# Loading the token tiles of a linear-attention stage one by one instead of in pairs

**Profiler page.** One profiled execution on the slowest core, in us unless ns is written; L12 is line 12 of the kernel. 1 busy time (PEld: TensorE's weight loads), 2 busy tenths in 40 slices (PEclk: granted clock), 3 DMA queues, 4 the chain that ended last, 5 costly groups with the idle time before them and its releaser, 6 DMA issues.

```text
span 3429.2 us, 40262 instructions; the slowest of 8 cores (3400.5 to 3429.2 us)
## 1 busy us (share of the span) xinstructions
PE 2879.8 (84%) x16601; PEld 1471.0 (43%) x16601; DVE 237.0 (7%) x513; ACT 831.6 (24%) x950; POOL 217.7 (6%) x396
## 2 busy tenths in 40 slices
PE   4666188889999999999999928999999999999990
PEld 4555044444444444444444403444444444444440
DVE  1111311100000000000000022220000000000002
ACT  3444233332222222222222223330000000000002
POOL 1111011100000000000000000000000000000000
PEclk9777599999999999999999958999999999999995
DMA  6675355556666556666665533222222212222112
GB/s 92 111 114 87 110 110 111 111 104 124 123 124 123 124 115 126 124 122 124 124 123 118 125 104 105 93 92 86 74 74 74 80 68 74 80 80 74 68 62 92
DMA packets 88144, 347.13 MB, mean 101 GB/s; under 512 B 9880, under 2 KB 9952, under 8 KB 69536
## 3 DMA queue, kind: packets, MB, share of 16 engines
q0 software_dynamic: 63776, 218.72, 34.3%
q10 hardware_dynamic: 14976, 92.28, 6.5%
q1 hardware_dynamic: 9216, 33.56, 2.8%
HBM read 361.83 MB, written 109.05 MB: 137 GB/s over the span
## 4 chain that ended last, share of the span: by engine, by line
PE 74%; ACT 5%; DMA 4%; DVE 3%; issue 2%; SPq 0%; ACTq 0%; DVEq 0%; POOLq 0%
PE PA L606 29%; PE PB L606 28%; PE PT L570 4%; PE PA L510 3%; PE PA L518 3%; PE PB L518 3%; PE PB L510 3%; ACT WTB L581 2%; DMA X1R<-x 2%; ACT WTB L477 1%; DMA X1R<-x1s 1%; ACT TS L342 1%; DVE X1F L371 1%; DVE X1F L678 1%; DVE X1F L403 1%
## 5 line engine op out<-in xcount | busy, mean ns | idle before, releaser
L606 PE MATMUL PA<-HB,WTB 128*128 128x512 bf16 x2560 | 567.7, 382 | 11.5 <-DMA WTB<-w3t 5.8
L606 PE MATMUL PB<-HB,WTB 128*128 128x512 bf16 x2560 | 563.5, 380 | 0.0
L606 PE MATMUL PA<-GB,WTB 128*128 128x512 bf16 x2048 | 452.5, 381 | 5.8 <-DMA WTB<-h2t 5.8
L606 PE MATMUL PB<-GB,WTB 128*128 128x512 bf16 x2048 | 449.9, 379 | 0.0
L606 PEld LDWEIGHTS PA<-HB,WTB 128*128 128x128 bf16 x2560 | 249.8, 98 | 308.8 <-issue 19.8
L606 PEld LDWEIGHTS PB<-HB,WTB 128*128 128x128 bf16 x2560 | 249.3, 98 | 293.3 <-issue 1.4
L581 ACT COPY WTB<-PT 128x1024 bf16<-128x1024 bf16 x288 | 282.5, 1014 | 214.6 <-PE PT L570 209.1
L606 PEld LDWEIGHTS PA<-GB,WTB 128*128 128x128 bf16 x2048 | 199.5, 98 | 242.2 <-issue 9.8
L606 PEld LDWEIGHTS PB<-GB,WTB 128*128 128x128 bf16 x2048 | 199.2, 98 | 234.0
L570 PE MATMUL PT<-IDB,WSB 128*128 128x128 bf16 x2304 | 164.1, 219 | 104.5 <-ACT WTB L581 99.5
L570 PEld LDWEIGHTS PT<-IDB,WSB 128*128 128x128 bf16 x2304 | 142.0, 98 | 149.6 <-issue 116.3
(11 more groups left out here) (116 smaller groups left out, 1339.1 us busy)
## 6 DMA issues: line engine op xcount, KB each, us to landing
WSB<-h POOLq DMA_DIRECT2D x128, 512.0 KB, 6.6
XB<-x POOLq DMA_DIRECT2D x64, 512.0 KB, 6.1
h1t<-WTB ACTq DMA_DIRECT2D x32, 1024.0 KB, 8.6
h2t<-WTB ACTq DMA_DIRECT2D x32, 1024.0 KB, 8.6
WTB<-h1t POOLq DMA_DIRECT2D x32, 1024.0 KB, 5.1
WTB<-h2t POOLq DMA_DIRECT2D x32, 1024.0 KB, 5.1
WSB<-w POOLq DMA_DIRECT2D x64, 256.0 KB, 5.8
wt<-WTB ACTq DMA_DIRECT2D x32, 512.0 KB, 6.3
```

The costliest lines, as they stand in the source:

```text
L606: first=first, last=last, src_buf=src_buf: fi(t.matmul(PP[rp][:, g_i * 512:(g_i + 1) * 512], WTB[:, so * H + b * 1024 + j * 128: so * H + ...
```

**Timings so far.**

| what | before |
|---|---|
| times of two runs | 3418.67 us and 3701.89 us (median 3560.28) |
| the profiled execution: its time, and its span | 3430.71 us, 3429.2 us |
| spans of the 8 cores in it | 3400.5 to 3429.2 us |
| TensorE (PE) busy, whole span | 2879.8 us (84%) |
| loads XB<-x | 64 of 512.0 KB (bf16), median 6.1 us from issue to landing |
| transposes at L257 | first 28.3 us, last 329.9 us |
| granted TensorE clock, mean of the slowest core | 0.936 |

**Task.**

```python
Q = einsum('bne,de->bnd', x, wq); K = einsum('bne,de->bnd', x, wk); V = einsum('bne,de->bnd', x, wv)
energy  = einsum('bnd,bne->bde', K, V)            # 64 x 64, a sum over all tokens
context = einsum('bnd,bde->bne', Q, energy) * sqrt(3 / 64)
x = layernorm(x + einsum('bnd,ed->bne', context, wo))
h = silu(tlin(x, w1)) * tlin(x, w2)               # tlin: x @ w.T times a scale per output
h = gelu(tlin(h, h1)); h = gelu(tlin(h, h2))
x = layernorm(x + tlin(h, w3))
```

**Patch.** Before, one load brings two tiles of 128 tokens into two neighbouring slots of XB, and waits until the second tile of the pair that held these slots has been transposed; it counts on one of two semaphores. After, every tile has a load of its own into its slot, which waits until the tile four before it has been transposed, and counts on one of four semaphores. Rows of x, the bytes and the size of XB stay as they are.

```diff
         if t_i < NT:
             r4 = t_i % 4
             r2 = t_i % 2
-            if t_i % 2 == 0:
-                pr = (t_i // 2) % 2
-                if t_i >= 4:
-                    w('g', 't', xtp[t_i - 3])
-                em('g', lambda g, t_i=t_i, r4=r4, pr=pr: g.dma_start(
-                    out=XB[:, r4 * E:(r4 + 2) * E].rearrange(
-                        "p (a f) -> p a f", a=2),
-                    in_=x[t_i * 128:(t_i + 2) * 128, :].rearrange(
-                        "(a p) f -> p a f", p=128)).then_inc(SGP[pr], 16))
-                xb_dma[t_i] = xb_dma[t_i + 1] = inc(f'g{pr}', 16)
-            w('t', f'g{(t_i // 2) % 2}', xb_dma[t_i])
+            if t_i >= 4:
+                w('g', 't', xtp[t_i - 4])
+            em('g', lambda g, t_i=t_i, r4=r4: g.dma_start(
+                out=XB[:, r4 * E:(r4 + 1) * E],
+                in_=x[t_i * 128:(t_i + 1) * 128, :]).then_inc(SGP[r4], 16))
+            xb_dma[t_i] = inc(f'g{r4}', 16)
+            w('t', f'g{r4}', xb_dma[t_i])
             if t_i >= 2:
                 w('t', 's', xte[t_i - 2])
```

**Outcome.** Change in run time: -1.7%.

| what | before | after |
|---|---|---|
| median time, all runs | 3434.38 us (10 runs) | 3372.04 us (12 runs) |
| ratio, 95% interval | | 0.9833 [0.9817, 0.9849] |
| span of the profiled execution | 3429.2 us | 3367.4 us |
| loading stage, first to last transposes, slowest core | 301.6 us | 244.2 us |
| the same, median of 8 cores | 287.4 us | 239.4 us |

In some executions one die ran at a lower granted clock than the other; the ratio leaves them out, and without them the medians are 3425.04 us before (6 runs) and 3368.48 us after (7 runs), 56.6 us apart. By the ratio the kernel is faster by 1.67%.

A forecast was written before the change was run, and what follows sets the result against it. The prediction took load latency in the first stage as the limit, no engine being full: a 7.5 us turn of four slots, 2.36 to about 1.87 us a tile, saves 63 us from 3418.67, giving 3356 us, range 3315 to 3415.

The forecast's parts named there:

- forecast of 1.87 us a tile: Pace of the first (loading) stage after the change, forecast to fall from 2.36 to about 1.87 us a tile.
- wake-up: In a turn of the four slots, the wait before a load's issue; no size of its own was given.
- 0.53 us of issue: In a turn of the four slots, GpSimd's time to issue one single-tile load, 0.53 us.
- 5.9 us to landing: In a turn of the four slots, a load's time to land, 5.9 us, from weight loads of the same size.
- 1.0 us of transposes: In a turn of the four slots, TensorE's eight transposes of a tile, 1.01 us at the low clock.
- 7.5 us for four slots: The loading stage's whole slot turn, claimed to be 7.5 us, or 1.9 us a tile.
- The DMA engines' floor: Lower limit on the loading stage's pace from the DMA engines' share of 0.73: 1.7 us a tile.
- TensorE's floor: Lower limit on the loading stage's pace: 2.0 us a tile at low clock, 1.2 at high, mixed 1.6 to 1.8.
- The forecast's way to a slower kernel: Single-tile loads queue at about 2.9 us each, 128 times 0.5 us more, 3485 us; slower by over 2% 0.07.
- 63 us: Saving forecast for the loading stage: 128 tiles times 0.49 us; nearer 45 us if the clock stays low.
- The forecast time of 3356 us: Whole kernel after the change, from 3418.67 us less the stage's saving; range 3315 to 3415 us.
- starting point: The undisturbed time of the whole kernel before, 3418.67 us, from which the saving was taken.

**Why the prediction was right.**

**Main cause.** The kernel gained 1.67% (ratio 0.9833) because the four slots that hold tiles of x go round faster. A slot is asked for again as soon as its own tile has been transposed, and its tile can be used as soon as it has landed itself; before, both waited for a second tile. A turn (from a slot's being free to its being free again) read from the traces took 9.52 us before and 7.31 us after, and the medians over the stage of the slowest cores are 9.57 and 7.53. Per tile of the loading stage that is 2.24 us before and 1.87 us after on the median core, 48 us over 128 tiles; on the core that was slowest, the stage went from 301.6 to 244.2 us, and TensorE's wait for x at the transposes from 108.7 to 69.3 us. Two kernels show that it is the turn, and neither the size of a load nor full DMA engines: with room for eight tiles instead of four, single loads took 207.4 us for the stage on the slowest core (whole kernel 3340.6 us), and paired loads took 206.2 us (best time 3336.03 us). Had pairs been the fault, they would have stayed slow; had the DMA engines been full with four single slots, more room would have changed nothing.

**Both halves count.** With single loads that still went out two at a time, the stage took 263.9 us on the median core; with single loads sent one by one, but used only when both tiles of a pair were there, 270.5 us. Of 48.0 us the earlier use of a landed tile alone gives 23.5 and the earlier issue alone 16.9, each from one profiled execution.

**The forecast of 1.87 us a tile was right in its sum, and its terms were less good.** It added a wake-up, 0.53 us of issue, 5.9 us to landing and 1.0 us of transposes to 7.5 us for four slots; the median turn was 7.53 on the slowest core. The time to landing counts from the start of the issue, so the issue stood in the sum twice; but the wake-up, which got almost nothing, takes 0.54 us from the end of the transposes to the start of the load, and happens to fill the gap. The 5.9 us came from weight loads of the same size and was met exactly (median 5.9). That is partly luck, since it isn't a constant of the load: on the two slowest cores the fastest single load landed in 4.0 us and the fastest pair in 5.1, and with eight slots the median was 11.5. A term was missing: TensorE starts on a tile 0.24 us after it has landed (median). In exchange the transposes took 0.61 us at the high clock, in the turn shown, instead of 1.0. On fixed cost the Trainium skill (DMA: Bandwidth & Descriptors, "Anatomy of one DMA — SWDGE (gpsimd) path") gives about 2.0 us a load plus its bytes at 436 GB/s. By that a tile of 524288 bytes (as read, in f32) would take 3.2 us and a pair 4.4, an estimate from that page; the fastest loads in the traces took 4.0 and 5.1, so the step of 1.1 us from one tile to two agrees and the fixed part is larger here.

**The floors.** The DMA engines' floor was put at 1.7 us a tile, from a busy share of 0.73; with eight slots the stage ran at 1.62 us and a share of 1.05. So the share was a fair guess of the rate but a poor mark of being full: at 0.96 there were still 37 us to be had on the slowest core (244.2 to 207.4). TensorE's floor was put at 1.6 to 1.8 us by holding the granted clock at its mean of 0.72, and that step was wrong: the clock went along with the waits. On the slowest cores it was 0.78 over the stage before, where TensorE idled 98.8 us, 0.90 after (67.7 us idle), and 1.00 with eight single slots (50.9 us idle), where TensorE's work is 156.47 us, or 1.22 us a tile. The Trainium skill (TensorE: Matmul & The Clock Gate, "Part 1: The HAM clock gate") says that the throttled state is the default and that activity releases it; these three numbers are in line with that.

**How much of the gain is the clock's own isn't settled.** On the slowest core 26.3 of the 57.4 us are busy time saved by the higher clock, and 31.1 are idle time. A low clock and a long stage go together on the cores of both kernels. Before, the three cores at 0.78 to 0.79 took 294.0 to 301.6 us and the five at 0.80 to 0.83 took 281.4 to 287.7; after, the four at 0.88 to 0.90 took 240.1 to 244.2 us and the four at 0.93 to 0.94 took 233.7 to 238.6. The difference can be small after the change: core 0 (clock 0.88, 178.23 us busy) needed 240.1 us and core 3 (clock 0.94, 167.06 us busy) 238.6, so most of core 3's shorter work turned into waiting. Whether the clock lengthens the stage or the waits of a longer stage lower the clock isn't shown, since no run held the clock fixed.

**The price of the other side.** The forecast's way to a slower kernel, single loads queueing at 2.9 us each, didn't occur: loads overlap, about three in flight (5.9 us to landing at 1.87 us a tile), and GpSimd's further issues (64 of 0.713 us before, 128 of 0.537 after) delay none that the pace needs, as the kernel with eight single slots shows at 1.62 us a tile.

**The total.** 63 us were forecast, and the medians of all runs differ by 62.3 (3434.38 - 3372.04), but that closeness is luck. By the medians of the executions that the ratio counts, 3425.04 and 3368.48 us, the gain was 56.6 us and the forecast of it about 6 us too large. The forecast time of 3356 us lies some 12 us below 3368.48, half from the gain and half from its starting point: 3418.67 us, the lower of the two times then known, is the lowest of ten. The gain was reckoned from the slowest core's 2.36 us a tile to 1.87; that was the pace of the median core after, while the slowest took 1.91 (244.2 / 128). So on the slowest cores of the two profiled executions the stage gave 57.4 us instead of 63, and 5 us that no term of the forecast held came because the first tile could be used at 23.3 instead of 28.3 us.

**What to carry to other kernels.**

When an engine waits for loads and neither it nor the DMA engines are full, take one slot's turn from the timeline (freed, load starts, used, freed again) and divide it by the tiles in the ring: that is the pace (here 9.57 / 4 = 2.39 us and 7.53 / 4 = 1.88 by the median turn, against 2.36 and 1.91 measured on the same cores). Cut the turn by freeing and handing over each slot on its own, or, where there is room, add slots; here the larger ring gave 2.8 to 2.9%, with either form of load, against 1.67% from the finer grain in the same space. Don't call the DMA engines full by their busy share alone: see whether more in flight raises the bytes per second or only the time to landing.

**What the runs showed that was not expected.**

The DMA share went above 1 (1.05 in the stage with eight slots), and at 0.96 the engines still had 18% of throughput left (137 to 162 GB/s written). Time to landing here followed how many loads were in flight: 5.9 us with four slots and 11.5 with eight for the same single load, 6.1 and 10.2 for pairs. And the cores drew together as the waits went: the stage took 281.4 to 301.6 us before over the eight cores, 233.7 to 244.2 after, and 206.2 to 208.9 with eight single slots.
